# Expert layer of a decoder block: W1 split once in the self-attention stage, expert rows gathered and scattered by index tables, combine with contiguous loads

### What is the reference?

```
x = layernorm(x + self_attention(x))
x = layernorm(x + cross_attention(x, ctx))
logits = x @ Wr + br;  w, e = top_2(softmax(logits));  w /= sum(w)
h = gelu(layernorm(x @ W1[e] + b1[e]) * g1[e] + be1[e])
y = sum over both of w * (h @ W2[e] + b2[e])
out = layernorm(x + y)
```

### Which lines change?

1. During self attention POOL loads W1 of all 16 experts in 32 halves, rounds to the high part, subtracts for the low part, and stores both to a scratch of 32 MB. The experts stage loads the split W1 (2 MB) where it loaded the raw one (1 MB) and splits no W1.
2. The slot array and its zeroing go. Routing builds, by comparisons on DVE and 32 small matmuls, a table that gives for every slot its pair (choice, token) or a spare row. POOL gathers a tile's 128 rows straight from x2 by token, and scatters the results by pair.
3. W2's high part and gelu's high part move from POOL to ACT; W2's low part is wholly DVE's. POOL keeps the inverse root and issues the gathers and scatters.
4. Combine loads contiguous rows on the sync queue.

```diff
 # self_attention, POOL
+            def load_expert(e, half):
+                pool.dma_start(e_raw[half][:], w1[bass.ds(e, 1), half * 256:(half + 1) * 256, :]
+                               .rearrange("o (t p) n -> p (o t) n", p=128)).then_inc(e_loaded[half], 16)
+
+            def split_expert(e, half, more):
+                n = e * 2 + half
+                hi, lo = e_split[half][:, 0], e_split[half][:, 1]
+                pool.wait_ge(e_loaded[half], (e + 1) * 16)
+                if not is_int(e, 0):
+                    pool.wait_ge(e_stored[half], e * 16)
+                own_instruction(pool, waits_alone)
+                pool_round(pool, hi, e_raw[half][:]).then_inc(e_hi_done, 1)
+                pool.wait_ge(e_hi_done, n + 1)
+                own_instruction(pool, waits_alone)
+                pool.tensor_tensor(lo, e_raw[half][:], as_f32(hi), ALU.subtract).then_inc(e_lo_done, 1)
+                pool.wait_ge(e_lo_done, n + 1)
+                pool.dma_start(w1_split[bass.ds(e, 1), :, :, 2 * half:2 * half + 2, :].rearrange("o p i t n -> p (o i) t n"),
+                               as_f32(e_split[half][:])).then_inc(e_stored[half], 16)
+                if more:
+                    load_expert(e + 1, half)
...
             with pool.Fori(1, B - 2) as b:
+                split_experts(b)
                 root(b)
                 split_x(b + 2)
...
 # self_attention, ACT
-                zero_slots(b)
 # routing, POOL
-        for c in range(TOP_K):
-            for t in range(TILES):
-                pool.indirect_dma_start(slot_x_dram, bass.IndirectOffsetOnAxis(ap=slot_i[:, c, t:t + 1].bitcast(U32), axis=0),
-                                        x2[:, t, :], None).then_inc(scattered, 16)
 # routing, PE
+        for k in range(PAIRS):
+            last = pe.matmul(code_bank[:, 0:2 * SLOT_TILES], in_row[:, k, :],
+                             of_tile[:, k].rearrange("p i t -> p (i t)"), start=(k == 0), stop=(k == PAIRS - 1))
 # routing, DVE
+        dve.tensor_tensor(in_row[:], along(iota_r[:], SLOT), each(row_f[:], SLOT), ALU.is_equal).then_inc(rows_done, 1)
+        st.step(dve.tensor_tensor(in_tile[:], along(iota_t[0:QT], SLOT_TILES), each(tile_f[:], SLOT_TILES), ALU.is_equal))
+
+        st.step(dve.tensor_tensor(of_tile[:, :, 0, :], in_tile[:], each(source[:], SLOT_TILES), ALU.mult))
+        dve.tensor_scalar(of_tile[:, :, 1, :], in_tile[:], iota_p[0:QT], None, ALU.mult).then_inc(tiles_done, 1)
...
 # experts, POOL
-                    pool_round(pool, w2_hi[q][:], w2_raw[q][:]).then_inc(w2_hi_done, 1)
...
-                    pool.tensor_tensor(w2_lo[q][:, 0:W2_POOL], w2_raw[q][:, 0:W2_POOL], as_f32(w2_hi[q][:, 0:W2_POOL]),
-                                       ALU.subtract).then_inc(w2_pool_done, 1)
...
-                    pool_round(pool, g_hi[q][:], g[q][:]).then_inc(g_hi_done, 1)
+            for i in range(N + 3):
+                if i + 2 < N:
+                    gather(i + 2)
+                if i >= 3:
+                    scatter(i - 3)
+                if i < N:
                     pool.wait_ge(mv_ready, i + 1)
...
 # experts, ACT
-                        act.copy(w1_hi[q][:], w1_raw[q][:]).then_inc(w1_hi_done, 1)
+                    act.copy(w2_hi[q][:], w2_raw[q][:]).then_inc(w2_hi_done, 1)
...
+                    act.copy(g_hi[q][:], g[q][:]).then_inc(g_hi_done, 1)
 # experts, DVE
-                    dve.tensor_tensor(w2_lo[q][:, W2_POOL:], w2_raw[q][:, W2_POOL:], as_f32(w2_hi[q][:, W2_POOL:]),
-                                      ALU.subtract).then_inc(w2_done, 1)
+                    dve.tensor_tensor(w2_lo[q][:], w2_raw[q][:], as_f32(w2_hi[q][:]), ALU.subtract).then_inc(w2_done, 1)
...
-                    dve.tensor_tensor(w1_lo[q][:], w1_raw[q][:], as_f32(w1_hi[q][:]), ALU.subtract).then_inc(w1_done, 1)
 # combine
-                    pool.indirect_dma_start(y[:, c, t, :], None, slot_y_dram,
-                                            bass.IndirectOffsetOnAxis(ap=slot_i[:, c, t:t + 1].bitcast(U32), axis=0))\
-                        .then_inc(gathered[t // 2], 16)
+                    sp.dma_start(y[:, c, 2 * n:2 * n + 2, :], y_rows[first:first + 2 * QT, :]
+                                 .rearrange("(t p) d -> p t d", p=QT)).then_inc(gathered[n], 16)
```

More of the change, by code:

```diff
@@ L140, in sem, with sem_for_pool_dma @@
         return Scope.made[self.phase, name]
+    def sem_for_pool_dma(self, name):
+        return Scope.kept.enter_context(self.nc.semaphore(f"{self.phase}_{name}"))
     def clear(self, over):
@@ L192, in self_attention @@
         xq = m.sb("xq", [128, INNER // 128, S])
-        zeros = m.sb("zeros", [128, SLOTS * D // (B * 128)])
+        zeros = m.sb("zeros", [SLOT, D])
+        e_raw = [m.sb(f"e_raw{n}", [128, 2, HID]) for n in range(2)]
+        e_split = [m.sb(f"e_split{n}", [128, 2, 2, HID], F32R) for n in range(2)]
         ring = [m.bank(f"ring{n}") for n in range(RING)]
@@ L206, in self_attention @@
         o_full, o_read = m.sem("o_full"), m.sem("o_read")
-        zeros_ready, slots_zeroed = m.sem("zeros_ready"), m.sem("slots_zeroed")
+        zeros_ready, spare_zeroed = m.sem("zeros_ready"), m.sem("spare_zeroed")
+        e_loaded, e_stored = ([m.sem_for_pool_dma(f"e_{x}{n}") for n in range(2)] for x in ("loaded", "stored"))
+        e_hi_done, e_lo_done = m.sem("e_hi_done"), m.sem("e_lo_done")
         x1_ready, x1_stored, xq_stored = m.sem("x1_ready"), m.sem("x1_stored"), m.sem("xq_stored")
@@ L285, in split_x, with split_experts @@
                 pool_round(pool, xT_hi[:], xT_raw[:]).then_inc(xT_hi_done, 1)
+            def load_expert(e, half):
[17 more added lines that the diff above has]
+                    load_expert(e + 1, half)
+            def split_experts(b):
+                for i in range(E // B):
+                    e = b * (E // B) + i
+                    for half in range(2):
+                        split_expert(e, half, not (is_int(b, B - 1) and i == E // B - 1))
             split_x(0)
+            for half in range(2):
+                load_expert(0, half)
             pool.memset(zeros[:], 0.0).then_inc(zeros_ready, 1)
@@ L297, in _ @@
             split_x(1)
+            split_experts(0)
             root(0)
@@ L300, in _ @@
             with pool.Fori(1, B - 2) as b:
+                split_experts(b)
                 root(b)
                 split_x(b + 2)
-            root(B - 2)
-            root(B - 1)
+            for b in (B - 2, B - 1):
+                split_experts(b)
+                root(b)
+            for half in range(2):
+                pool.wait_ge(e_stored[half], E * 16)
         @block.scalar
         def _(act):
-            slots = slot_x_dram.rearrange("r d -> (r d)").rearrange("(b p k) -> b p k", b=B, p=128)
-            def zero_slots(b):
-                act.dma_start(slots[bass.ds(b, 1)].rearrange("o p k -> p (o k)"), zeros[:]).then_inc(slots_zeroed, 16)
             for n in range(NW):
@@ L350, in _ @@
             act.wait_ge(zeros_ready, 1)
+            act.dma_start(x2_rows[TOKENS:TOKENS + SLOT, :], zeros[:]).then_inc(spare_zeroed, 16)
             batches(act, body)
             x1T_split(B - 1)
-            act.wait_ge(slots_zeroed, 16 * B)
+            act.wait_ge(spare_zeroed, 16)
         @block.vector
@@ L1449, in _, with routing @@
             router(B - 1)
-def routing(nc, stack, block, logits_dram, x2_dram, slot_x_dram, slot_of_dram, weight_dram, expert_dram):
+def routing(nc, stack, block, logits_dram, weight_dram):
     N = TILES * E
+    PAIRS = TOP_K * TILES
     m = Scope(nc, stack, "rt")
@@ L1468, in routing @@
     iota_t = m.sb("iota_t", [128, SLOT_TILES])
+    iota_r = m.sb("iota_r", [QT, SLOT])
+    iota_p = m.sb("iota_p", [128, 1])
+    source = m.sb("source", [QT, PAIRS])
     lower = m.sb("lower", [QT, 128], BF16)
@@ L1476, in routing @@
     tmp = m.sb("tmp", [QT, TILES, E])
-    slot_f = m.sb("slot_f", [QT, TOP_K, TILES])
-    slot_i = m.sb("slot_i", [QT, TOP_K, TILES], I32)
+    slot_f = m.sb("slot_f", [QT, PAIRS])
+    tile_f, tile_i = m.sb("tile_f", [QT, PAIRS]), m.sb("tile_i", [QT, PAIRS], I32)
+    row_f = m.sb("row_f", [QT, PAIRS])
+    in_row = m.sb("in_row", [QT, PAIRS, SLOT], BF16)
+    in_tile = m.sb("in_tile", [QT, PAIRS, SLOT_TILES])
+    of_tile = m.sb("of_tile", [QT, PAIRS, 2, SLOT_TILES], BF16)
+    code, spare = m.sb("code", [128, SLOT_TILES]), m.sb("spare", [128, SLOT_TILES])
+    code_i, token_i = m.sb("code_i", [128, SLOT_TILES], I32), m.sb("token_i", [128, SLOT_TILES], I32)
     weight = m.sb("weight", [QT, TOP_K, TILES])
@@ L1482, in routing @@
     expert_i = m.sb("expert_i", [128, SLOT_TILES], I32)
[L1483 to L1486 removed]
+    rank_bank, code_bank = m.bank("rank"), m.bank("code_bank")
+    loaded, consts_done = m.sem("loaded"), m.sem("consts_done")
     shifted, exp_done = m.sem("shifted"), m.sem("exp_done")
     chosen_ready, rank_ready = m.sem("chosen_ready"), m.sem("rank_ready")
[L1489 to L1490 removed]
```

(207 more changed lines are left out.)

56 lines of the change are left out of this document (21 added, 35 removed).

### Where does the old version spend its time?

The page is one execution under the profiler, slowest core; times in us unless marked ns, Lnnn a source line. Parts: engine busy times, 40 slices in busy tenths (PEclk is TensorE's granted clock), DMA queues, the critical chain, the costliest instruction groups (busy, mean ns, idle before and its releaser), DMA issues. The chain is left out here.

```text
span 2817.8 us, 40713 instructions
## 1 busy us (share of the span) xinstructions
PE 2366.9 (84%) x13639; PEld 2105.5 (75%) x13639; DVE 1662.6 (59%) x2831; ACT 1026.6 (36%) x1932; POOL 805.0 (29%) x725
## 2 busy tenths in 40 slices
PE   7999599999999999599999999999878177777770
PEld 6999498888898898588888988988856055555550
DVE  4444454664664564545645745744666378888885
ACT  2111143443453453424534533533421044444431
POOL 0000221221221221212211211211222466666664
PEclk9999799999999999799999999999988589899885
DMA  4333502101201200222112012011053734432217
GB/s 141 108 120 108 170 1 64 59 13 54 63 22 41 63 24 7 90 67 64 24 39 63 24 39 63 24 39 31 7 168 89 228 128 137 134 113 100 75 60 216
DMA packets 119937, 217.04 MB, mean 77 GB/s; under 512 B 15541, under 2 KB 56613, under 8 KB 118853
## 3 DMA queue, kind: packets, MB, share of 16 engines
q1 hardware_dynamic: 107284, 178.90, 20.5%
q10 hardware_dynamic: 7472, 22.68, 2.0%
q0 software_dynamic: 5120, 14.68, 1.7%
HBM read 215.01 MB, written 55.74 MB: 96 GB/s over the span
## 5 line engine op out<-in xcount | busy, mean ns | idle before, releaser
L799 POOL TENSOR_SCALAR xa_probs<-xa_probs,xa_stat 112x752 f32<-112x752 f32 x256 | 227.8, 894 | 1211.7 <-DVE xa_stat L985 1211.7
L89 PE MATMUL xa_ring<-xa_ctx_hi,xa_wk_hi 128*128 128x376 f32 x1024 | 351.9, 344 | 65.0 <-POOL xa_ctx_lo L787 48.9
L90 PE MATMUL xa_ring<-xa_ctx_lo,xa_wk_hi 128*128 128x376 f32 x1024 | 348.7, 341 | 0.0
L91 PE MATMUL xa_ring<-xa_ctx_hi,xa_wk_lo 128*128 128x376 f32 x1024 | 347.7, 340 | 0.0
L944 DVE TENSOR_TENSOR xa_v<-xa_ring,xa_v 128x512 fp32r<-128x512 f32 x96 | 66.4, 692 | 453.4 <-ACT xa_v L836 443.3
L89 PE MATMUL xa_ring<-xa_wv_hi,xa_ctx_hi 128*128 128x512 f32 (+1 forms) x768 | 306.5, 399 | 4.4 <-DVE xa_k L952 3.4
L90 PE MATMUL xa_ring<-xa_wv_lo,xa_ctx_hi 128*128 128x512 f32 (+1 forms) x768 | 303.0, 395 | 0.0
L91 PE MATMUL xa_ring<-xa_wv_hi,xa_ctx_lo 128*128 128x512 f32 (+1 forms) x768 | 302.5, 394 | 0.0
L861 ACT ACTIVATE xa_probs<-xa_scores,xa_stat 112x752 f32<-112x752 f32 x256 | 227.2, 888 | 205.9 <-DVE xa_stat L975 199.2
L89 PEld LDWEIGHTS xa_ring<-xa_ctx_hi,xa_wk_hi 128*128 128x128 f32 x1024 | 198.5, 194 | 72.1 <-issue 49.3
L972 DVE TENSOR_REDUCE xa_stat<-xa_scores 112x1 f32<-112x752 f32 x256 | 238.6, 932 | 0.5
(11 more groups left out here) (253 smaller groups left out, 5530.0 us busy)
## 6 DMA issues: line engine op xcount, KB each, us to landing
ex_w_raw<-in_L_ffn_W_dram SPq DMA_DIRECT2D x86, 1024.0 KB
xa_raw<-in_ctxT_dram SPq DMA_DIRECT2D x62, 750.0 KB, 6.0
xa_q_raw<-qT_scratch SPq DMA_DIRECT2D x32, 448.0 KB, 6.3
slot_x_scratch<-sa_zeros ACTq DMA_DIRECT2D x8, 1376.0 KB, 4.8
ex_x<-slot_x_scratch SPq DMA_DIRECT2D x43, 256.0 KB, 2.6
slot_y_scratch<-ex_y ACTq DMA_DIRECT2D x43, 256.0 KB, 2.0
qT_scratch<-sa_xq SPq DMA_DIRECT2D x8, 896.0 KB, 4.2
oT_scratch<-xa_oT SPq DMA_DIRECT2D x16, 448.0 KB, 3.1
```

The source lines that it names most:

```text
L89: pe.matmul(out, stat_hi, mov_hi, start=first, stop=False)
L90: pe.matmul(out, stat_hi, mov_lo, start=False, stop=False)
L91: return pe.matmul(out, stat_lo, mov_hi, start=False, stop=last)
L799: pool.tensor_scalar(probs[:, h % 2, j, 0:KW], probs[:, h % 2, j, 0:KW], stat[:, h, j, 3:4], 1.0, ALU.mult, ALU.mult).then_inc(probs_ready, 1)
```

### How fast was the old version?

| what | before |
|---|---|
| median of 3 runs | 2814.96 us (2814.65 to 2815.78) |
| span of the profiled execution | 2817.8 us |
| busy in the span: PE, DVE, ACT, POOL | 84%, 59%, 36%, 29% |
| experts, steady stretch 2300 to 2400 us: PE, DVE, ACT, POOL | 73, 83, 45, 70 of 100 us |

### Faster or slower?

The kernel now needs 4.2% less time.

The changed kernel takes 2694.95 us (median of 4 runs, 2691.08 to 2704.01); beside it the kernel before took 2814.81 us. The ratio is 0.9579, 95% interval 0.9562 to 0.9596: 4.2% faster, inside the forecast range of 2635 to 2725 and 20 us above its likeliest value.

A forecast was written before the change was run, and what follows sets the result against it. The prediction took VectorE and GpSimd together to bound expert tiles, afterwards a ring through the engines' orders. Sum: 2815 - 120 (experts) - 25 (routing) - 8 (combine) + 13 (self attention) = 2675 us, 8 times in 10 between 2635 and 2725.

The forecast's parts named there:

- The limit of a tile before: Expert tiles: VectorE and GpSimd bind together, in each other's way; period 11.5 us, VectorE busy 9.5 us, TensorE 8.5.
- The new limit: Expert tiles after the change: a ring through the engines' orders takes about 8.3 us, a little above TensorE's 7.5 to 8.
- The forecast links: Expert tile's ring: root about 1.5 us, normalization and copy 1.3, W2's high part 1.92, low part 2.26, pick and statistics 1.1.
- allowance for gaps: Expert tile's ring: gaps between its links are included in the forecast of about 8.3 us.
- The term of the experts: Experts stage: 43 tiles, each 2.8 us shorter at 8.7 us, make 120 us less.
- some late weights: Experts stage: weights that land late raise the tile from about 8.3 us to the 8.7 taken.
- Routing: Routing stage: loses 32 scatters, 42 us with gaps, pays about 17 us for table and first gather: 25 us less.
- Combine: Combine stage: left with transfers, which would take 45 us of the 58 at full share; 8 us less taken.
- Self attention: Self attention: TensorE binds, most added transfers hide; GpSimd's splits ahead of the root and collisions with VectorE cost about 13 us.
- The case named for a slower kernel: Self attention: 32 splits hold each batch's root, growth over 160 us, kernel about 2850 us; chance of slower 0.05.

### Why was the prediction right?

**The main cause.** The kernel is faster because a tile of the experts stage takes 8.33 us instead of 11.54 when nothing disturbs it (8.97 on average): a ring of instructions through VectorE, GpSimd and ScalarE became shorter. In the old ring VectorE and GpSimd each held the other's next short instruction. Two parts of the change were needed: W1 split ahead, and the rest, which takes W2's and gelu's work off GpSimd and gives it the gathers. From the kernel before, splitting W1 ahead by itself brought a tile to 9.70 us; with the change but W1 still split in the loop a tile took 10.26 us; together 8.33 us. The two gains, 1.84 and 1.28 us, nearly add up to the whole of 3.21.

**The limit of a tile before** was named rightly: VectorE and GpSimd bound together and in each other's way. In the timeline before, gelu's 128x512 subtraction took 2.37 us: it started 0.07 us after W2's rounding on GpSimd had started, and ended 0.54 us after that had ended; with GpSimd's tensor work gone the same instruction takes 0.67 us. The 128x1 step of the root went from 2.03 us beside VectorE's subtraction of W1 to 0.19 with that subtraction taken out. The Trainium skill, page SBUF — State Buffer, section Who interferes with whom, says that a VectorE instruction with two SBUF inputs contends with a GpSimd instruction that reads SBUF, and that the order of issue decides which of the two blocks the other. The traces agree: VectorE's subtraction started 0.3 us ahead of GpSimd's step, and the step ended within 0.1 us of the subtraction's end, in the kernel before and again when W1's split was put back (2.02 us).

**The new limit** was forecast at about 8.3 us: statistics, root, normalization, copy of y, W2's high part on ScalarE, its low part on VectorE, statistics again. It came out at 8.33. By starts in one undisturbed tile, normalization and copy take 1.14 us (forecast 1.3), W2's high part 1.95 (1.92), its low part with pick and statistics 3.65 (3.4), the root 1.59 (1.5). The forecast links add up to 8.1, and its allowance for gaps made them 8.3; the near hit is the sum of small misses both ways. That it is this ring was shown by opening it: with only the statistics moved ahead of W2's low part the kernel took 2641.0 us instead of 2695, at a mean distance of 7.66 us.

**The term of the experts was mis-sized: 120 us forecast, 97.6 measured.** The prediction took 8.7 us for the mean tile, a surcharge of 0.4 "with some late weights". The mean was 8.97. Late weights were part of it: ScalarE waited for W2 in eight tiles, which hold 10.5 of the 27 us above 8.33 a tile. The larger part, 15 us in seven tiles, was not forecast: the gathered rows of x. Where a gather is issued just behind a 2 MB load of W1, it lands up to 8.8 us after its issue instead of 3.5. With the later loads of W1 left out all steady tiles took 8.33 us, the kernel 2667.4 us; ScalarE's waits for W2 were gone, and of TensorE's for rows two were left in the whole stage. The sum itself: 42 distances, not 43, shrank from 11.45 to 8.97 us on average, which is 104 us, and the end of the stage, which the prediction left as it was, grew by 6.5: from the last normalization to the first instruction of combine 20.7 us pass instead of 14.2.

**Routing** gained 27.5 us (forecast 25). The last scatter before was issued at 2241.2 us, 42 us after the slots were known; now the first transposes start 17.7 us after the slots are known, of which the comparisons on VectorE take 8.5 and the 32 small matmuls 2.5.

**Combine** gained 7.0 us (forecast 8), but not for the reason given, so the hit is luck. The prediction left the stage to its transfers. In the trace VectorE has its first rows 8.3 us after their load was issued and 9.1 us into the stage. For the next 40 us it waits for rows only once more, 0.9 us; the last 9 us are the last normalization and stores. From its first rows on, VectorE's work sets the time, with transfers at a share of 0.84 beside it.

**Self attention** lost 12.1 us (forecast 13). The first rounding of x is 1 us later, the first batch loses 5 us, since the root stands behind four splits in GpSimd's order (57.2 us instead of 45.4), and six later batches 0.83 us each (34.76 us against 33.93), of which TensorE's waits for the low part of the transposed x1 show 0.7: 7.7 us in all against 2.8. The case named for a slower kernel, splits that hold the root of each batch for 160 us in all, did not come (its 2850 us would have needed some 188 us of growth; 160 gives 2822 by the prediction's own sum): in later batches four splits take about 25 us of a batch of 34.8 us and GpSimd still waits 8 to 9 us for TensorE. With W1's split put back into the loop, self attention was at 306.6 us again.

**Not forecast:** the unchanged cross attention and output stages took 8.3 us less in this trace. Over the traces of this study cross attention took 1732 to 1739 us; what moves it was not looked for. The 8.3 us make up for part of the 22 us by which the experts fell short, which is luck too.

**What stays open.** What the move of W2 and gelu off GpSimd gives when rows are still scattered and gathered as before was not run. Undone in the changed kernel it costs all of the experts' gain (11.57 us a tile, 2802.1 us in all, where W1 split ahead in the kernel before gave 9.70), but there GpSimd issues a gather and a scatter of 1.0 to 1.5 us for each tile as well, and is full: gather, scatter, W2's two parts, root and gelu's rounding leave it 1.2 us of 11.5. So this part of the change is also what makes room for the gathers.

### What carries over to other kernels?

An engine that is busy 80% of a stage need not be its limit by work: look for instructions whose time does not follow their size, and see at whose end they end; then write down the ring of engine orders round one period and add its links, which gave 8.1 us for this kernel's new period of 8.33 before any allowance for gaps. Work that is done ahead in a stage with an idle engine is worth what it held up in the ring: here 1.84 us a tile, less than the 2.26 us that VectorE alone spent on it. A ring can also be cut by a change of order alone: moving the statistics ahead of one subtraction on VectorE took 54 us off the changed kernel.

### What did the runs show of the hardware?

A gather of 128 rows of 2 KB beside a 2 MB load of another queue landed after up to 8.8 us, against 3.5 at the median. With 1 MB loads of raw W1 in their place the worst was 6.9 us (the median 4.4), and with no later loads of W1 it was 3.9. So splitting a weight ahead (which doubles its bytes) had a price in the latency of a small transfer that stood next to it.

An experts stage that ends with an indirect scatter issued by GpSimd handed over 10.2 us after that issue began (2621.3 to 2631.6 us), and the transfer engines moved nothing from about 2624 to 2631 us; with the plain store on ScalarE's queue it was 2.5 us. What fills this time was not tried.
